# Fetching the last tile of five first-layer buckets row by row from the Sync engine

**Profile.** How to read it: one execution, slowest core, us unless ns; L and a number is a source line. 1 busy time by engine, 2 the same in 40 slices (tenths; PEclk the granted TensorE clock), 3 DMA queues, 4 the chain that set the end, 5 groups by cost and what they waited for, 6 DMA issues and landing times.

```text
span 1169.4 us, 21371 instructions
## 1 busy us (share of the span) xinstructions
PE 911.7 (78%) x4573; PEld 672.1 (57%) x4573; DVE 852.8 (73%) x2428; ACT 467.9 (40%) x979; POOL 797.7 (68%) x841
## 2 busy tenths in 40 slices
PE   7946999999999999999996767767665655655552
PEld 6624777777777777777774445444444434444431
DVE  6756899899899898998972877877785544444434
ACT  4800467667676676676654333333320000000000
POOL 1267577777777777777732777777777777777770
PEclk9957899999999999999998888888887787678776
DMA  6464456556556556566432333333333333333355
GB/s 192 132 219 107 139 163 190 190 163 206 174 167 212 163 187 194 164 191 188 144 123 100 110 108 106 109 106 107 110 105 110 110 107 110 109 108 111 107 100 132
DMA packets 63435, 165.90 MB, mean 142 GB/s; under 512 B 16470, under 2 KB 30134, under 8 KB 60216
## 3 DMA queue, kind: packets, MB, share of 16 engines
q0 software_dynamic: 39984, 110.85, 34.2%
q1 hardware_dynamic: 20392, 51.65, 12.6%
q10 hardware_dynamic: 2944, 2.17, 0.6%
HBM read 131.70 MB, written 33.30 MB: 141 GB/s over the span
## 4 chain that ended last, share of the span: by engine, by line
POOL 54%; issue 19%; PE 13%; DMA 5%; DVE 4%; SPq 3%; ACT 2%; DVEq 0%; POOLq 0%; ACTq 0%
POOL G L476 27%; POOL G L491 26%; PE bank L1354 4%; PE bank L1377 3%; DMA G<-xt_table,idx 3%; PE bank L1441 2%; SPq L338 2%; DMA G<-z_table,idx 1%; PE bank L1187 1%; DVE pos L601 1%; ACT Hs L1027 1%; PE bank L1219 1%; ACT hn L1054 1%; SPq L335 1%; DVE xs L1011 1%
## 5 line engine op out<-in xcount | busy, mean ns | idle before, releaser
L476 POOL DMA_INDIRECT G<-z_table,idx x416 | 400.5, 963 | 136.9 <-issue 129.7
L491 POOL DMA_INDIRECT G<-xt_table,idx x406 | 384.2, 946 | 160.5 <-issue 118.9
L1441 PE MATMUL bank<-G,scratch 128*128 128x256 f32 x812 | 306.8, 507 | 182.1 <-DMA G<-xt_table,idx 159.9
L1441 PEld LDWEIGHTS bank<-G,scratch 128*128 128x128 f32 x812 | 179.5, 248 | 242.4 <-issue 123.5
L989 DVE TENSOR_TENSOR U<-U,bank 128x256 f32 x416 | 174.2, 419 | 190.7 <-PE bank L1441 178.0
L1354 PE MATMUL bank<-G,scratch 128*128 128x260 f32 x832 | 193.9, 391 | 20.3 <-DVE G L904 20.0
L618 DVE TENSOR_SCALAR Ls<-iota,plo,dig 125x128 f16<-125x128 f16 x800 | 187.2, 336 | 23.2 <-PE bank L1260 23.2
L1027 ACT ACTIVATE Hs<-step,nphi 125x418 f16<-125x418 f16 (+1 forms) x400 | 189.3, 554 | 0.0
L1354 PEld LDWEIGHTS bank<-G,scratch 128*128 128x128 f32 x832 | 158.6, 193 | 49.7 <-issue 25.6
L1377 PE MATMUL bank<-U,hT 128*128 128x256 f32 x800 | 179.7, 384 | 1.5 <-ACT hT L1120 1.5
L1377 PEld LDWEIGHTS bank<-U,hT 128*128 128x128 f32 x800 | 152.8, 192 | 23.4 <-ACT hT L1120 1.4
(11 more groups left out here) (220 smaller groups left out, 508.3 us busy)
## 6 DMA issues: line engine op xcount, KB each, us to landing
xt_table<-U SPq DMA_DIRECT2D x24, 1024.0 KB, 5.2
X<-xt_table SPq DMA_DIRECT2D x832, 1.0 KB
rows<-lof_rows SPq DMA_DIRECT2D x23, 544.0 KB
X<-xt_table ACTq DMA_DIRECT2D x448, 1.0 KB
G<-z_table,idx POOLq DMA_INDIRECT x416
G<-xt_table,idx POOLq DMA_INDIRECT x406
z_table<-U SPq DMA_DIRECT2D x25, 132.0 KB, 1.7
xs<-in_x_dram SPq DMA_DIRECT2D x4, 768.0 KB, 10.7
```

Source lines behind the costliest of these rows:

```text
L476: pool.indirect_dma_start(G[:, i % 2 * T + k, :], None, z_table, bass.IndirectOffsetOnAxis(ap=idx0[:, q:q + 1], axis=0),).then_inc(s_g[i % ...
L491: pool.indirect_dma_start(G[:, t % (RB * K), 0:D], None, xt_table, bass.IndirectOffsetOnAxis(ap=idx1[:, t:t + 1], axis=0),).then_inc(s_g1[ ...
L1441: T_.matmul(bank[k % AB][:, 0:D], O[:, slot, :], messages1, start=True, stop=True).then_inc(s_agg1, 1)
```

**Timings so far.**

| what | value |
|---|---|
| profiled execution's own time | 1171.34 us |
| its span in the profile | 1169.4 us |
| TensorE, VectorE, ScalarE, GpSimd busy | 911.7, 852.8, 467.9, 797.7 us |
| layer-zero gathers, L476 | 416, 63.5 to 596.1 us |
| layer-one gathers, L491, first start | 634.04 us |
| TensorE busy from 144 to 553 us | 399.21 of 409.00 us |
| load of `rows`, 544 KB, issue to landing (the one that GpSimd issues) | 5.3 us |
| L765 starts, the aggregation behind it starts | 475.28, 477.86 us |

**Task.**

```python
def layer0(h, W, attn, src, dst):            # for each of 4 heads of 64
    z = h @ W[hd].T
    e = leaky_relu((z @ a_src)[src] + (z @ a_dst)[dst], 0.01)
    ex = exp(e - segment_max(e, dst)[dst])
    alpha = ex / maximum(segment_sum(ex, dst)[dst], 1e-9)
    return segment_sum(alpha[:, None] * z[src], dst)      # heads side by side

def layer1(h, src, dst, edge_type, weight, bias):         # 8 relations
    xt = einsum('ni,rio->rno', h, weight)
    return relu(segment_sum(xt[edge_type, dst], src) + bias)

h = maximum(layernorm(x), 0)
x = x + layer0(h, W, attn, src, dst)
h = maximum(layernorm(x), 0)
x = x + layer1(h, src, dst, edge_type_8, weight, bias)
```

**Patch.** For the buckets at places 5, 9, 13, 17 and 21 of the order, GpSimd leaves out the last of the 17 gathers. The Sync engine fetches the 128 rows of that tile with one DMA each, in four parts of 32 rows, one part in each of its four bucket steps up to that bucket, behind the load of `rows` and the store of the table slice. The row numbers come from an integer copy that VectorE writes into the space of `w_rows`; the rows land in the space of `w0T`. ScalarE copies them into `G` at the start of the bucket step before, and VectorE waits for that copy before the logits. Three semaphores are folded into others to make room.

```diff
+BY_ROWS0 = (5, 9, 13, 17, 21)
+PART = P // 4
...
+        by_row0 = w_rows[0:TG, :, :].rearrange("p j d -> p (j d)").bitcast(i32)
+        X0 = w0T[:, 0, 0:ZW]
...
-            return 16 * sum(tiles_in(ORDER[a]) for a in range(i % 2, i + 1, 2))
+            return 16 * sum(tiles_in(ORDER[a]) - (a in BY_ROWS0) for a in range(i % 2, i + 1, 2))
...
+            for r in range(ZR):
+                sp.wait_ge(s_zout[r], 16 * len(range(r, NB, ZR)))
+
+            def fetch_rows0(i, part):
+                if part == 0 and i > BY_ROWS0[0]:
+                    sp.wait_ge(s_taken0, BY_ROWS0.index(i))
+                c, p = divmod(ORDER[i] * T + T - 1, TG)
+                for r in range(part * PART, (part + 1) * PART, ROWS_AT_ONCE):
+                    regs = [sp.alloc_register(f"row0_{i}_{r + k}") for k in range(ROWS_AT_ONCE)]
+                    sp.load(regs, by_row0[p:p + 1, c * P + r:c * P + r + ROWS_AT_ONCE])
+                    for k in range(ROWS_AT_ONCE):
+                        n = sp.snap(regs[k], donate=True, min_val=0, max_val=NB * P - 1)
+                        sp.dma_start(X0[r + k:r + k + 1, :], z_table[ds(n, 1), :]).then_inc(s_xrow0, 16)
 
             for b in range(2, NB):
                 sp.wait_ge(s_OT, b - 1)
...
                 if b >= 4:
                     store_xt(b - 4)
+                for i in BY_ROWS0:
+                    if i - 3 <= b <= i:
+                        fetch_rows0(i, b - (i - 3))
...
-                for k in range(tiles_in(b)):
+                for k in range(tiles_in(b) - (i in BY_ROWS0)):
...
+            V.tensor_copy(by_row0.rearrange("p (c e) -> p c e", c=NCH), rowT[:, :, :])
...
                 dve.wait_ge(s_g[i % 2], landed(i))
+                if i in BY_ROWS0:
+                    dve.wait_ge(s_taken0, BY_ROWS0.index(i) + 1)
...
+            def take_rows0(i):
+                act.wait_ge(s_agg, i - 1)
+                act.wait_ge(s_xrow0, (BY_ROWS0.index(i) + 1) * 16 * P)
+                A.copy(G[:, i % 2 * T + T - 1, :], X0).then_inc(s_taken0, 1)
+
             for i in range(2, NB - 1):
                 n0, n1 = columns_of(i)
+                if i + 1 in BY_ROWS0:
+                    take_rows0(i + 1)
                 copy_xt(i - 2, 0, 2)
```

More of the change, by code:

```diff
@@ L242, in build @@
         weights = bank[1][:, T * 6 * H:T * 7 * H].rearrange("p (k h) -> p k h", h=H)
-        s_xlast, s_xpad, s_dst, s_edges, s_w0, s_attn, s_azero, s_w1, s_bias = (
-            sem(n) for n in ("x_last_in", "x_pad", "targets_in", "edges_in", "w0_in", "attn_in", "attn_zeroed", "w1_in", "bias_in"))
+        s_xpad, s_dst, s_edges, s_w0, s_attn, s_azero, s_weights1 = (
+            sem(n) for n in ("x_pad", "targets_in", "edges_in", "w0_in", "attn_in", "attn_zeroed", "weights1_in"))
+        s_xrow0, s_taken0 = sem("rows0_in"), sem("rows0_taken")
         s_x = [sem(f"x_in{c}") for c in range(XC)]
@@ L371, in _ @@
             sp.wait_ge(s_xpad, 1)
-            sp.dma_start(xs[0:rest, NB - 1, :], x[full:N, :]).then_inc(s_xlast, 16)
+            sp.dma_start(xs[0:rest, NB - 1, :], x[full:N, :]).then_inc(s_x[XC - 1], 16)
             sp.wait_ge(s_padk, 1)
@@ L380, in _ @@
             sp.dma_start(e_nxt[:, :], columns(key_pad[1:E + 1])).then_inc(s_keyn, 16)
-            sp.dma_start(bias_b[:, :], bias.rearrange("(a d) -> a d", a=1).to_broadcast((P, D))).then_inc(s_bias, 16)
+            sp.dma_start(bias_b[:, :], bias.rearrange("(a d) -> a d", a=1).to_broadcast((P, D))).then_inc(s_weights1, 16)
             for b in range(NB):
@@ L401, in _ @@
                     for j in range(2):
-                        sp.dma_start(w1s[:, j, :, :], w1[:, j * P:(j + 1) * P, :].rearrange("r p o -> p r o")).then_inc(s_w1, 16)
+                        sp.dma_start(w1s[:, j, :, :], w1[:, j * P:(j + 1) * P, :].rearrange("r p o -> p r o")).then_inc(s_weights1, 16)
                 if b >= 4:
                     store_xt(b - 4)
+                for i in BY_ROWS0:
+                    if i - 3 <= b <= i:
+                        fetch_rows0(i, b - (i - 3))
             for i in range(NB - 4, NB - 1):
@@ L660, in bucket_stats @@
             def bucket_stats(c):
-                dve.wait_ge(s_x[c], 16)
+                dve.wait_ge(s_x[c], 32 if c == XC - 1 else 16)
                 for b in range(c * (NB - 1) // XC, (c + 1) * (NB - 1) // XC):
@@ L687, in _ @@
             bucket_stats(3)
-            dve.wait_ge(s_xlast, 16)
             for b in range(NB - 1, NBP):
@@ L1157, in _ @@
             copy_xt(i, 0, 4)
-            act.wait_ge(s_bias, 16)
+            act.wait_ge(s_weights1, 48)
             n = 2 * R
@@ L1405, in _ @@
                 if i == 1:
-                    pe.wait_ge(s_w1, 32)
+                    pe.wait_ge(s_weights1, 48)
                 if i >= 1:
```

**Effect.** Slower: a run takes 4.4% more time than it did.

The changed kernel takes 1224.68 us (median of 4 runs, 1223.12 to 1225.89) against 1172.06 us before: 52.6 us more, ratio 1.0445 with a 95% interval of 1.0432 to 1.0458. The profiled execution took 1223.12 us, with a span of 1221.2 us.

What follows compares the result with a forecast made beforehand. The engines' loop (21.1 us a bucket) to bucket 11, then GpSimd's gathers (21.6 us), were to bound the stage. 1172.2 - 4.8 + 23 to 36 + 10 to 15 gave 1200 to 1218; lower part taken: 1203 us, range 1186 to 1220.

Steps and rivals of the forecast that it cites:

- What bounds the stage: Stage from 144 to 553 us: engines' own loop sets the pace to bucket 11, 21.1 us a bucket, then gathers, 21.6 us.
- The late load: Sync's queue: 32 rows delay the load of places, landing 2.5 to 4 us late; costs 23 to 36 us in all.
- ScalarE's wait for the fetched rows: ScalarE waits for a tile's last 32 rows, delaying table copies: 2 to 3 us for each of five tiles, 10 to 15 us.
- The saved gathers: GpSimd's five gathers fewer, 6.3 us of issue, return at most 4.8 us, the gathers' cost beyond the loop.

**Why the prediction was wrong.**

The main cause of the slowdown from 1172.1 to 1224.7 us is that the Sync engine spends 17 us on issuing 32 row DMAs ahead of the load of the broadcast places. That load then goes out 18.4 us after the store of a table slice and lands 4.1 us later, while VectorE wants it 18.9 us after the store. With the fetches left in place, but all tiles gathered by GpSimd again and no copy or wait for the fetched rows, the kernel took 1227.6 us; with the same bytes then sent by one DMA instead of 32 it took 1172.4 us; with half of the rows, one DMA each again, it took 1173.7 us. So it is Sync's issue time, not the traffic, and it has a threshold. The Trainium skill, in "Perfetto Trace Analysis", section "What 'DMA-bound' means", says that where the issuing engine's track is solid with DMA slices, that window is descriptor generation, not data movement. The trace agrees: slices of 16.70 and 17.02 us for 32 rows, while the load behind them still lands 4.1 us (median) after its issue.

The prediction had the direction, this cause and its place right. Its 1203 us, 31 us more than before, and its range up to 1220 us missed the measured 1224.7 us, 52.6 us more. Point by point:

- **What bounds the stage.** The prediction took the engines' own loop, 21.1 us a bucket, as the pace up to bucket 11, and the gathers, 21.6 us, from there on. The runs do not speak against it: with the load of the places moved ahead of the fetches and five gathers fewer, the later buckets without a stall took about 21.1 us, though there the stalls of other buckets give the gathers a lead as well. The loss lies wholly in 18 of the buckets in which Sync's fetches stand ahead of a load (437.1 us instead of 384.1).
- **The late load.** The prediction had the load land 2.5 to 4 us too late, 1.3 to 2 us a bucket, 23 to 36 us in all. This was the right mechanism, a little too small. The load goes out 18.4 us after the store, not 17.4, since 1.3 to 1.6 us pass between the store and the first row. TensorE waits 37.1 us for messages in these buckets. The lateness does close over two buckets, but as one wait of 3.0 to 4.7 us in every second bucket rather than 1.3 to 2 us in each.
- **The clock was not in the sum: this is the step that failed.** The prediction priced a wait of TensorE at its length and put what follows it at nothing. Behind each of these nine waits the mean granted clock of the next 2.8 us was 0.50 to 0.73, that is at the 1.2 GHz level for all or part of it, and the nine aggregations took 9.1 to 10.6 us instead of 7.7, 17.5 us more in all. With matmuls on zeros that kept TensorE busy through the waits, the aggregations were back at 7.6 to 7.7 us and the kernel took 1211.4 us, 13.3 us less, which is inside the predicted range. The Trainium skill, in "TensorE: Matmul & The Clock Gate", section "What's actually happening", says that the throttled clock is the default and activity releases it. This trace agrees: 0.50 behind an idle wait of 4.69 us, and 0.96 in the 3 us of matmuls after that.
- **ScalarE's wait for the fetched rows.** The prediction added 10 to 15 us for it, 2 to 3 us for each of five tiles. It costs nothing on top: the late load has already delayed the bucket, so ScalarE waits 7.2 us in all, and without this wait the kernel was no faster (1227.6 us). By itself it would be far dearer than was put. With only the load moved ahead of the fetches the kernel took 1207.4 us, and with the copy of the rows moved as well 1173.9 us, so 33 us, 7 us for each of five tiles: in the one looked at, a stall of 5.7 us and again the lower clock behind it. About 2 us of each wait belong to that order, in which the load ahead of the rows sends them out later.
- **The saved gathers.** At most 4.8 us were to come back; they did not show as time. With both waits out of the way the kernel took 1173.9 us, not 1167.4. There Sync's fetches wait for ScalarE's late copy, store and load go out late beside the gather that ends a bucket, and that gather lands in 6.95 instead of 2.73 us. That this is what eats the gain is read from the trace; no run shows it alone.

In these 18 buckets TensorE is idle for 35.5 us more, which the 37.1 us of waits for messages cover, and busy for 17.5 us more, as much as the nine slow aggregations are longer: together the 53.0 us. That the forecast came as near as 1203 us is partly luck. It counted 10 to 15 us for a wait that cost nothing on top, and nothing for a clock that cost 17.5 us; the gathers and the late load alone give 1190 to 1203 us.

**What to carry to other kernels.**

An engine that issues DMAs in program order has a budget: the time from its last fixed event (here the store of a table slice) to the moment at which the next thing behind the new work is needed, less the landing time. Here that was 19 us less 4: with 16 rows the load went out 10 us after the store and nothing was lost, with 32 rows it went out 18 us after it. Put the urgent transfer ahead of the bulk, and place the consumer's wait where its engine has nothing urgent behind it. Price a new stall of TensorE at more than its length, and do not add two waits in the same loop: measure each with the other removed, since one hides the other.

**What the runs showed of the hardware that was not expected.**

- Idle waits of TensorE of 3.0 to 4.7 us were each followed by a mean granted clock of 0.50 to 0.73 over the next 2.8 us, and a stall of 5.7 us in another place of the loop by 0.50 over the next 3.6 us (273.40 to 277.00 with the load ahead). The aggregations behind the nine waits took 1.5 to 2.9 us longer, and matmuls on zeros in the gap made the kernel 13.3 us faster.
- With both the store and the load of the places ahead of the fetches, the first row went out 2.9 to 4.2 us after the load, where nothing else held Sync up. Behind a store alone it was 1.3 to 2.2 us, and behind a load alone (88.58 to 89.89 in the changed kernel) 1.3 us. No run shows why.
